# One attention and feed-forward block on one core: high parts, two factors and two subtractions on other engines, values in one run, a 128-wide transposition of the maxima, and new queue orders

## The chip, the cores and the metric

The kernel runs on one core of a Trainium2 chip. The metric is the device time of one execution in microseconds; the median of several runs counts. A core has TensorE (PE in the rows; PEld is its weight load, which can overlap a matmul), VectorE (DVE), ScalarE (ACT), GpSimd (POOL) and SyncE (SP), which here issues the transfers. Each engine works through its own queue in order, and the queues are tied by semaphores only.

## What is computed

128 sequences of 128 tokens with 256 features go through a cross-attention block (16 heads of 16 features, causal mask, keys and values from a second input) and then through a gated feed-forward block whose weights are ternary and whose activations are rounded to 8 bits by row.

```python
def _act_quant(x):
    scale = 127.0 / jnp.clip(jnp.max(jnp.abs(x), axis=-1, keepdims=True), 1e-05)
    xq = jnp.clip(jnp.round(x * scale), -128.0, 127.0) / scale
    ...
gate = jax.nn.silu(_bitlinear(x, w_gate))
up = _bitlinear(x, w_up)
return _bitlinear(gate * up, w_down)
...
x = x + jnp.tanh(g_xattn[0]) * xattn(_layernorm(x), ctx_1024, ctx_1024, ...)
x = x + jnp.tanh(g_ffn[0]) * ffn(_layernorm(x), ...)
```

## The kernel before

**Work and stages.** A tile is one sequence (128 rows). The loop `walk(body)` runs over pairs of tiles, i from -3 to 67, and each body has an even and an odd section. It is a software pipeline: in the section of tile t the attention of t, the output projection of t-1, the feed-forward of t-2 and its down projection of t-4 are at work, while the scores' row maxima are taken one tile ahead and the projections of Q, K and V are made two pairs ahead (K and V in even sections, Q in odd ones). The order on each engine is written out by hand, one `body` per engine; a call stands for a fixed group of instructions with its waits.

**Precision.** The projections work with 256-column f32r operands split into a high and a low part, `TERMS` being high·high, low·high, high·low. `inputs_t` transposes the inputs into PSUM (bank 5, `IN_T`); ScalarE copies them to `c_f` (context) or `x_f` (normed x); before, GpSimd's `input_hi` rounds that copy to the high part and `input_lo` subtracts to the low part, and `project_qk` on TensorE waits for both. Q and K are then split in three bf16 parts: ScalarE's `first_part`, a subtraction `rest` (before: GpSimd), ScalarE's `second_part`, GpSimd's `third_part`. SP's `stack` transfers spread these parts over partitions, `spread_q`, `spread_k` for the rough scores and `spread_q_all`, `spread_k_all` for the exact ones.

**Attention.** `rough(c, half)` makes scores for the row maxima in banks 0 and 1, `top` on VectorE reduces them, `split_max` on GpSimd makes two bf16 rows per head in `mx`, `max_t` on TensorE transposes `mx` into bank 0, ScalarE's `max_rows` copies that to `m_rows`, and SP sends the rows into `q_all`. `scores(c, half)` is followed by ScalarE's `exp`. `values(c, half)` multiplies: each of its 16 matmuls fills 32 columns of TensorE's array, at one of four places. Then ScalarE copies to `o_raw`, `out_natural` transposes, VectorE scales (`out_recip`, `out_scale`), `out_t` transposes again and is split in high (ScalarE) and low (VectorE) for `out_proj`.

**Feed-forward.** VectorE: `residual`, `second_stats`, `second_norm`; ScalarE: `centre`; VectorE: `row_top`, `row_scales`; GpSimd: `quantise`; TensorE: `quant_t`; ScalarE: `quant_t`; TensorE: `gate` and `up`, in two halves each; ScalarE: `tanh` with the factor `G_FACTOR`; VectorE: `gated_up`, `gated`, `hidden_top`, `hidden_scales`; GpSimd: `quantise_hidden`; SP: `hidden_t`; TensorE: `down`; VectorE: `result` with the factor `y_f`. The factors `G_FACTOR`, `H_OWN` and `y_f` are 128x1 operations of GpSimd before.

**Lines that matter below** (kernel before): L570 rough scores, L577 `max_t`, L591 exact scores, L603 `values`, L610 `out_natural`, L626 `out_proj`, L655 `project_qk`, L680 and L692 `gate` and `up`; L799 `exp`, L823 copy of the transposed inputs; L960 `gated`, L1006 `hidden_top`, L1039 a 128x2 step of the first layer norm; L1207 `input_lo`, L1213 `rest`.

Of the kernel before, what the change touches and what calls it, by code (L numbers as in the profile page):

```python
# [26 lines left out]
def flamingo_block(nc, x, ctx_in, g_x, g_f, wq, bq, wk, bk, wv, bv, wo, bo, w_gate, w_up, w_down, out):  # L27
# [21 lines left out]
    with es:  # L49
# [48 lines left out]
        mx = sb("mx", [P, MAX_ROWS, HPC, DC], BF16)  # L98
# [65 lines left out]
        with nc.Block() as block:  # L164
# [61 lines left out]
            def _(pool):  # L226
# [8 lines left out]
                nc.gpsimd.memset(ones_b[:, :], 1.0)  # L235
                nc.gpsimd.memset(zeros[:, :], 0.0).then_inc(zeroed, 1)
# [177 lines left out]
        MAX_T = bank(0).bitcast(BF16)[0:MAX_ROWS * HEADS, 0:P]  # L414
# [42 lines left out]
        with nc.Block() as block:  # L457

            @block.sync
            def _(sp):  # L460
# [58 lines left out]
                def body(i):  # L519
                    even = Section(i, 0)  # L520
                    odd = Section(i, 1)
                    odd_before = Section(i - 1, 1)
                    if even.spreads:
                        spread_q(even)
                    if odd_before.spreads:
                        spread_k_all(odd_before)
                    if even.ahead:
                        max_rows(even)
                    if even.flip:
                        hidden_t(even)  # L530
                    if even.down:
                        store(even)
                    if even.spreads:
                        spread_q_all(even)
# [4 lines left out]
                    if odd.ahead:  # L539
                        max_rows(odd)  # L540
                    if even.more:
                        load_ctx(even)
                    if odd.spreads:
                        spread_k(odd)
                    if odd.flip:
                        hidden_t(odd)

# [6 lines left out]
            def _(pe):  # L554
# [41 lines left out]
                def values(c, half):  # L596
# [4 lines left out]
                    for n in range(HPC * half, HPC * (half + 1)):  # L601
                        g, j = n // 4, n % 4
                        last = nc.tensor.matmul(B6[VW * j:VW * (j + 1), g * P:(g + 1) * P], v_sb[:, (c.t // 2) % 3, c.s, n, :],  # L603
                                                prob_t[:, n, :], start=True, stop=True)
                    last.then_inc(pv_mm[half], 1)
# [108 lines left out]
                def body(i):  # L714
# [5 lines left out]
                    if odd_before.outp:  # L720
                        out_t(odd_before)
                    if odd_before.ffn:
                        gate(odd_before, 0)
                    if even.ahead:
                        rough(even, 0)
                    if odd_before.ffn:
                        up(odd_before, 0)
                    if odd_before.outp:
                        out_proj(odd_before)
                    if odd_before.projects:  # L730
                        project_qk(odd_before)
                    if even.ahead:
                        rough(even, 1)
                    if even.attn:
                        scores(even, 0)
                    if odd_before.ffn:
                        up(odd_before, 1)
                        gate(odd_before, 1)
                    if odd_before.attn:
                        values(odd_before, 0)  # L740
                        values(odd_before, 1)
                    if odd_before.projects:
                        project_v(odd_before)
                    if even.ahead:
                        max_t(even)
                    if even.outp:
                        out_natural(even)
                    if even.projects:
                        inputs_t(even)
                    if even.attn:  # L750
                        scores(even, 1)
                    if even.ffn:
                        quant_t(even)
                    if even.down:
                        down(even)
                    if even.outp:
                        out_t(even)
                    if even.ffn:
                        gate(even, 0)
                    if odd.ahead:  # L760
                        rough(odd, 0)
                    if even.ffn:
                        up(even, 0)
                    if even.outp:
                        out_proj(even)
                    if even.projects:
                        project_qk(even)
                    if odd.ahead:
                        rough(odd, 1)
                    if even.ffn:  # L770
                        up(even, 1)
                    if even.attn:
                        values(even, 0)
                    if even.ffn:
                        gate(even, 1)
                    if even.attn:
                        values(even, 1)
                    if odd.attn:
                        scores(odd, 0)
                    if odd.ahead:  # L780
                        max_t(odd)
                    if odd.outp:
                        out_natural(odd)
                    if odd.down:
                        down(odd)
                    if odd.projects:
                        inputs_t(odd)
                    if odd.ffn:
                        quant_t(odd)
# [5 lines left out]
            def _(act):  # L795
# [6 lines left out]
                def max_rows(c):  # L802
# [3 lines left out]
                    nc.scalar.copy(m_rows[:, :], MAX_T).then_inc(m_cp, 1)  # L806
# [12 lines left out]
                def inputs_t(c):  # L819
# [3 lines left out]
                    nc.scalar.copy(dst[:, :], IN_T).then_inc(done, 2)  # L823

# [36 lines left out]

                def quant_t(c):
# [4 lines left out]
                def body(i):  # L867
# [3 lines left out]
                    if odd_before.attn:  # L871
# [432 lines left out]
```

## Time and profile before

| | before |
|---|---|
| median of 3 runs | 1551.51 us (1550.65 to 1551.83) |
| the profiled execution, whole time | 1554.63 us |
| its span | 1552.8 us |
| PE busy | 1475.0 us (95%) |
| DVE busy | 1265.4 us (81%) |
| POOL busy | 1241.8 us (80%) |
| ACT busy | 998.1 us (64%) |
| 16 DMA engines, queue of SP | 63.3% of the span |

The page's 40 slices show TensorE 9 of ten or more from the third slice to the next to last, at full granted clock. From about 107 to 1490 us the program repeats one pattern, a pair of tiles, every 22.53 us. Busy times of matmuls overlap (a matmul's end is modelled), so the step from one group's start to the next group's start is what a group costs; rows of the timeline are read that way here.

### The profile page before, as it was taken

What the parts mean: (1) busy time and instruction counts of PE and PEld (TensorE: products, weight loads), DVE (VectorE), ACT (ScalarE), POOL (GpSimd) and SP (SyncE); (2) the same over time, 40 slices, a digit from 0 to 9 for tenths busy, and PEclk for the clock granted to TensorE, in tenths of its full rate; (3) what the DMA queues carried; (4) which work ended last, traced back from release to release, by engine and by line L of the source; (5) the groups of instructions that cost most, each with busy time, mean ns of one, the idle gap of its engine ahead of it and who ended that gap; (6) DMA issues with size and microseconds to landing.
All of it is one profiled execution on the core that took longest, in us unless ns stands there. A gap on an engine that the chain in (4) does not pass through costs nothing.

```text
span 1552.8 us, 49004 instructions
## 1 busy us (share of the span) xinstructions
PE 1475.0 (95%) x16206; PEld 1184.5 (76%) x16206; DVE 1265.4 (81%) x2970; ACT 998.1 (64%) x1865; POOL 1241.8 (80%) x2131
## 2 busy tenths in 40 slices
PE   3489999999999999999999999999999999999995
PEld 2367888888787878888887888788787878888862
DVE  5148888888888888888888888888888888888885
ACT  2147677666766766676667667666766766676662
POOL 1368888888888888888888888888888888888853
PEclk9589999999999999999999999999999999999997
DMA  7346766666667666666676667667766666677641
GB/s 189 96 134 153 168 164 169 171 159 163 167 170 162 170 166 159 170 166 170 158 168 165 168 163 167 170 158 166 168 168 164 167 168 163 163 167 171 161 105 50
DMA packets 378309, 247.14 MB, mean 159 GB/s; under 512 B 177996, under 2 KB 377804, under 8 KB 378060
## 3 DMA queue, kind: packets, MB, share of 16 engines
q1 hardware_dynamic: 376780, 243.87, 63.3%
q8 instruction: 133, 2.18, 0.6%
q14 instruction: 116, 0.95, 0.2%
q10 hardware_dynamic: 1280, 0.14, 0.1%
HBM read 37.88 MB, written 16.78 MB: 35 GB/s over the span
## 4 chain that ended last, share of the span: by engine, by line
PE 90%; issue 3%; POOL 1%; DVE 1%; DMA 0%; ACT 0%; SPq 0%; POOLq 0%; DVEq 0%; ACTq 0%
PE psum L655 12%; PE psum L603 9%; PE psum L680 7%; PE psum L570 7%; PE psum L591 7%; PE psum L703 7%; PE psum L692 7%; PE psum L668 6%; PE psum L584 6%; PE psum L626 6%; PE psum L610 5%; PE psum L642 3%; PE psum L564 3%; PE psum L616 2%; PE psum L577 1%
## 5 line engine op out<-in xcount | busy, mean ns | idle before, releaser
L934 DVE TENSOR_REDUCE row_max<-psum 128x8 f32<-128x1024 f32 x256 | 313.5, 1225 | 32.1 <-PE psum L570 30.2
L813 ACT ACTIVATE th<-psum,sm 128x512 f32<-128x512 f32 x256 | 176.9, 691 | 171.7 <-issue 91.3
L799 ACT ACTIVATE prob_t<-psum 128x1024 f32<-128x1024 f32 x256 | 263.0, 1027 | 0.4 <-PE psum L591 0.4
L954 DVE SCALAR_TENSOR_TENSOR gu<-th,psum 128x512 f32<-128x512 f32 x256 | 174.4, 681 | 45.8 <-ACT th L813 40.0
L960 DVE TENSOR_TENSOR h<-gu,psum 128x512 f32<-128x512 f32 x256 | 171.0, 668 | 4.2 <-POOL hq L1178 0.3
L570 PE MATMUL psum<-k_rough,q_rough 128*128 128x128 bf16 x2048 | 158.0, 221 | 5.8 <-DMA q_rough<-q_t 5.8
L591 PEld LDWEIGHTS psum<-q_all,k_all 128*128 128x128 bf16 x2048 | 134.9, 97 | 35.8
L603 PEld LDWEIGHTS psum<-prob_t,v_sb 128*32 128x32 f32 x4096 | 100.2, 109 | 80.7 <-issue 80.6
L692 PE MATMUL psum<-wu_t,xq_t 128*128 128x512 f16 x512 | 153.2, 381 | 4.3 <-DVE gu L954 4.2
L591 PE MATMUL psum<-q_all,k_all 128*128 128x128 bf16 x2048 | 155.7, 219 | 0.0
L680 PE MATMUL psum<-wg_t,xq_t 128*128 128x512 f16 x512 | 153.9, 382 | 1.4 <-ACT xq_t L864 0.7
L1006 DVE TENSOR_REDUCE sm<-h 128x1 f32<-128x1024 f32 x128 | 154.9, 1210 | 0.2
L1178 POOL TENSOR_SCALAR hq<-h,sm 128x1024 f16<-128x1024 f32 x128 | 143.6, 1122 | 11.9
L603 PE MATMUL psum<-prob_t,v_sb 128*32 128x128 f32 x4096 | 151.4, 277 | 0.3 <-issue 0.3
L703 PE MATMUL psum<-wd_t,h_t 128*128 128x256 f16 x1024 | 135.2, 276 | 8.9 <-DMA h_t<-hq 8.9
L570 PEld LDWEIGHTS psum<-k_rough,q_rough 128*128 128x128 bf16 x2048 | 133.5, 99 | 6.3 <-issue 6.2
L626 PE MATMUL psum<-w_t,o_t 128*128 128x256 f32 x768 | 135.5, 312 | 0.7 <-DVE o_t L964 0.4
L831 ACT ACTIVATE k_f<-psum,bk_c 128x256 f32<-128x256 f32 x128 | 53.8, 471 | 120.7 <-PE psum L655 120.7
L584 PE MATMUL psum<-ident_b,causal 128*128 128x392 bf16 x512 | 127.5, 330 | 0.6 <-ACT prob_t L799 0.6
L626 PEld LDWEIGHTS psum<-w_t,o_t 128*128 128x128 f32 x768 | 109.2, 189 | 20.1 <-ACT o_t L817 2.3
L703 PEld LDWEIGHTS psum<-wd_t,h_t 128*128 128x128 f16 x1024 | 98.2, 99 | 21.2 <-issue 10.8
L655 PE MATMUL psum<-xn_t,w_t 128*128 128x256 f32 x768 | 107.7, 290 | 6.9 <-POOL xn_t L1207 5.0
(126 smaller groups left out, 3603.5 us busy)
## 6 DMA issues: line engine op xcount, KB each, us to landing
k_all<-k_t SPq DMA_DIRECT2D x384, 128.0 KB, 2.5
q_all<-q_t SPq DMA_DIRECT2D x384, 128.0 KB, 2.5
k_rough<-k_t SPq DMA_DIRECT2D x192, 128.0 KB, 3.4
q_rough<-q_t SPq DMA_DIRECT2D x192, 128.0 KB, 2.4
c_in<-in_ctx SPq DMA_DIRECT2D x64, 256.0 KB
x_in<-in_x SPq DMA_DIRECT2D x64, 256.0 KB
out<-y SPq DMA_DIRECT2D x128, 128.0 KB
q_all<-m_rows SPq DMA_DIRECT2D x128, 8.0 KB
```

Source lines behind the costliest of these rows:

```text
L570: last = nc.tensor.matmul(ROUGH_S[:, n * P:(n + 1) * P], q_rough[p % 2][:, n, half, s, :], k_rough[p % 2][:, n, half, s, :], start=False, ...
L584: nc.tensor.matmul(early, causal[:, :], ident_b[:, 0:MASK_COLS].unsqueeze(1).to_broadcast((P, 4, MASK_COLS)), start=True, stop=False, skip ...
L591: last = nc.tensor.matmul(S_T[:, n * P:(n + 1) * P], k_all[p % 2][:, n, half, s, :], q_all[p % 2][:, n, half, s, :], start=False, stop=n % ...
L603: last = nc.tensor.matmul(B6[VW * j:VW * (j + 1), g * P:(g + 1) * P], v_sb[:, (c.t // 2) % 3, c.s, n, :], prob_t[:, n, :], start=True, sto ...
L626: last = nc.tensor.matmul(XO_PS, o_t[:, a, ic, :], w_t[3][:, w, ic, :], start=n == 0, stop=n == 3 * DC - 1)
L655: last = nc.tensor.matmul(B6[:, oc * 2 * P:(oc + 1) * 2 * P], w_t[n_w][:, w, ic, oc * P:(oc + 1) * P], src[:, a, ic, :], start=n == 0, sto ...
L680: last = nc.tensor.matmul(GATE, xq_t[:, ic, :], wg_t[:, ic, half * HALF:(half + 1) * HALF], start=ic == 0, stop=ic == DC - 1)
L692: last = nc.tensor.matmul(UP, xq_t[:, ic, :], wu_t[:, ic, half * HALF:(half + 1) * HALF], start=ic == 0, stop=ic == DC - 1)
L703: nc.tensor.matmul(DOWN, h_t[:, c.t % 2, k, :], wd_t[:, k, :], start=k == 0, stop=False)
L799: nc.scalar.activation(prob_t[:, HPC * half:HPC * (half + 1), :].rearrange("p h q -> p (h q)"), S_T, ACT.Exp).then_inc(p_ok[half], 1)
L813: nc.scalar.activation(th[:, half, :], GATE, ACT.Tanh, scale=row(sm, c.s, G_FACTOR)).then_inc(th_ok[half], 1)
L934: nc.vector.tensor_reduce(out=row_max[:, HPC * half:HPC * (half + 1)], in_=ROUGH_S.rearrange("p (h k) -> p h k", k=P), axis=AX.X, op=ALU.m ...
```

## The change

- `mx` gets 8 rows for each of its 16 heads in place of 2 (128 columns in place of 32; the added ones stay zero), and `max_t` transposes all 128 columns; `m_rows` still takes the first 32 rows.
- `values` is one call for both halves; in even sections it was two, with `gate(even, 1)` between them.
- The high part of the transposed inputs is made by ScalarE straight from PSUM, behind its copy to `c_f` or `x_f`; `input_hi` of GpSimd is gone. `up(c, 0)`, which overwrites bank 5, waits for it.
- `rest` is made by VectorE, `G_FACTOR` and `y_f` by ScalarE (128x1 activations), `H_OWN` stays on GpSimd within `quantise`. GpSimd loses several waits that no longer order anything; VectorE's `row_scales` gets a wait on `gs_ok`.
- The bodies of all five queues are written in another order.

```diff
-        mx = sb("mx", [P, MAX_ROWS, HPC, DC], BF16)
+        mx = sb("mx", [P, STEP, HPC, DC], BF16)
...
+                nc.gpsimd.memset(mx[:, :, :, :].rearrange("p n x c -> p (n x c)"), 0.0)
...
-        MAX_T = bank(0).bitcast(BF16)[0:MAX_ROWS * HEADS, 0:P]
+        MAX_T = bank(0).bitcast(BF16)[:, 0:P]
...
-                    pe.wait_ge(p_ok[half], c.tile(0))
...
+                    for half in range(2):
+                        pe.wait_ge(p_ok[half], c.tile(0))
...
-                            pe.wait_ge(ctx_cp if c.s == 0 else xn_cp, c.pair(0))
+                            pe.wait_ge(ctx_hi if c.s == 0 else xn_hi, c.pair(0))
...
                     nc.scalar.copy(dst[:, :], IN_T).then_inc(done, 2)
+                    high, used, made_hi = (c_t, v_mm, ctx_hi) if c.s == 0 else (xn_t, q_mm, xn_hi)
+                    wait(act, used, c.pair(1))
+                    nc.scalar.copy(high[:, HI].rearrange("p c q -> p (c q)"), IN_T).then_inc(made_hi, 2)
...
+                def gate_factor(c):
+                    t = 1 - c.s
+                    act.wait_ge(x_scale_ok, c.tile(1))
+                    wait(act, th_ok[1], c.tile(3))
+                    nc.scalar.activation(row(sm, t, G_FACTOR), row(sm, t, X_SCALE), ACT.Identity, scale=cst[:, 0:1]).then_inc(gs_ok, 1)
...
+                def rest(c):
+                    whole, parts, ready, done = (k_f, k_t, k_p1, k_rest) if c.s == 0 else (q_f, q_t, q_p1, q_rest)
+                    dve.wait_ge(ready, c.pair(0))
+                    nc.vector.tensor_tensor(whole[:, :], whole[:, :], parts[:, 0].rearrange("p c s t -> p (c s t)"),
+                                            ALU.subtract).then_inc(done, 2)
...
-                def input_hi(c):
...
-                    for half in range(2):
-                        pool.wait_ge(s_max[half], t + 1)
+                    pool.wait_ge(s_max[1], t + 1)
```

TensorE, from the second `up` of an even section to the next tile's `out_natural`, before (32x128 marks matmuls of 32 columns; the line with `mx` is `max_t`):

```order
L692 MATMUL psum<-wu_t,xq_t 128x512 x2
L603 MATMUL psum<-prob_t,v_sb 32x128 x8
L680 MATMUL psum<-wg_t,xq_t 128x512 x2
L603 MATMUL psum<-prob_t,v_sb 32x128 x8
L584 MATMUL psum<-ident_b,causal 128x4x98 x2
L591 MATMUL psum<-q_all,k_all 128x128 x8
L577 MATMUL psum<-ident_b,mx 32x128
L610 MATMUL psum<-ident,o_raw 128x128 x4
```

The same place after the change:

```order
L695 MATMUL psum<-wu_t,xq_t 128x512 x2
L683 MATMUL psum<-wg_t,xq_t 128x512 x2
L606 MATMUL psum<-prob_t,v_sb 32x128 x16
L566 MATMUL psum<-causal,ident_b 128x4x48 x2
L572 MATMUL psum<-k_rough,q_rough 128x128 x8
L586 MATMUL psum<-ident_b,causal 128x4x98 x2
L593 MATMUL psum<-q_all,k_all 128x128 x8
L613 MATMUL psum<-ident,o_raw 128x128 x4
L645 MATMUL psum<-ident,xn 128x128 x4
L714 MATMUL psum<-ident,xq 128x128 x2
L579 MATMUL psum<-ident_b,mx 128x128
```

The two runs of 32-column matmuls are one, the odd tile's second rough scores stand behind it, and `max_t` has 128 columns. (This excerpt is from the start of the program, where `down` isn't at work yet; later it stands between L645 and L714.)

VectorE at the end of an even section, before (from `out_scale` of the odd section on, L947 writes `o_n`; L1006 is `hidden_top`, L1024 `result`, L964 the low part of `out_t`, L934 `top`):

```order
L947 TENSOR_TENSOR o_n<-psum,row_rcp 128x256
L1006 TENSOR_REDUCE sm<-h 128x1
L1024 SCALAR_TENSOR_TENSOR y<-psum,y_f,x 128x256
L964 TENSOR_TENSOR o_t<-psum,o_t 128x256
L1014 TENSOR_SCALAR sm<-sm 128x1
L1017 RECIPROCAL sm<-sm 128x1
L934 TENSOR_REDUCE row_max<-psum 128x8
```

And after:

```order
L955 TENSOR_REDUCE row_max<-psum 128x8
L981 TENSOR_TENSOR h<-gu,psum 128x512
L962 RECIPROCAL row_rcp<-psum 128x16
L968 TENSOR_TENSOR o_n<-psum,row_rcp 128x256
L1028 TENSOR_REDUCE sm<-h 128x1
L1067 TENSOR_TENSOR k_f<-k_f,k_t 128x512
L1046 SCALAR_TENSOR_TENSOR y<-psum,y_f,x 128x256
L985 TENSOR_TENSOR o_t<-psum,o_t 128x256
L1036 TENSOR_SCALAR sm<-sm 128x1
L1039 RECIPROCAL sm<-sm 128x1
L955 TENSOR_REDUCE row_max<-psum 128x8
```

The subtraction L1067 stands between `hidden_top` and the two steps on which TensorE's `out_proj` waits.

GpSimd around the low part of x (L1207, after: L1202), before:

```order
L1213 TENSOR_TENSOR k_f<-k_f,k_t 128x512
L1197 TENSOR_SCALAR xn_t<-x_f 128x512
L1207 TENSOR_TENSOR xn_t<-x_f,xn_t 128x512
L1166 TENSOR_SCALAR sm<-sm,cst 128x1
L1168 TENSOR_SCALAR sm<-sm,cst 128x1
L1174 TENSOR_SCALAR sm<-sm 128x1
L1178 TENSOR_SCALAR hq<-h,sm 128x1024
```

And after:

```order
L1216 TENSOR_SCALAR mx<-row_max 128x16
L1218 TENSOR_TENSOR mx<-row_max,mx 128x16
L1202 TENSOR_TENSOR xn_t<-x_f,xn_t 128x512
L1188 TENSOR_SCALAR sm<-sm 128x1
L1192 TENSOR_SCALAR hq<-h,sm 128x1024
```

The subtraction of K, the high part and two of the three 128x1 steps between are gone from this queue.

## Rows read from the trace of the kernel before

**Rows 1.** The page, part 1: busy time, share of the span, instructions

```profile
PE 1475.0 (95%) x16206; PEld 1184.5 (76%) x16206; DVE 1265.4 (81%) x2970; ACT 998.1 (64%) x1865; POOL 1241.8 (80%) x2131
```

**Rows 2.** Windows, one pair: length; PE, PEld, DVE, ACT, POOL busy; clock, DMA

```profile
783.59:806.12 22.53, 22.52 (x253) 18.22 (x252) 19.34 (x47) 15.42 (x29) 19.32 (x34) 1.00 0.66 161
```

**Rows 3.** Timeline of PE, runs of `values`: start us, length us, what

```profile
782.63 0.59 PE L692 MATMUL psum<-wu_t,xq_t 128*128 128x512 f16 x2
783.07 0.59 PE L680 MATMUL psum<-wg_t,xq_t 128*128 128x512 f16 x2
783.59 1.08 PE L603 MATMUL psum<-prob_t,v_sb 128*32 128x128 f32 x32
784.60 1.68 PE L668 MATMUL psum<-w_t,c_t 128*128 128x256 f32 x12
...
794.15 0.65 PE L603 MATMUL psum<-prob_t,v_sb 128*32 128x128 f32 x16
794.73 0.61 PE L680 MATMUL psum<-wg_t,xq_t 128*128 128x512 f16 x2
795.26 0.64 PE L603 MATMUL psum<-prob_t,v_sb 128*32 128x128 f32 x16
795.84 0.51 PE L584 MATMUL psum<-ident_b,causal 128*128 128x392 bf16 x2
```

**Rows 4.** The same timeline, around `max_t` and, to compare, around L711

```profile
787.64 0.61 PE L591 MATMUL psum<-q_all,k_all 128*128 128x128 bf16 x8
788.08 0.28 PE L711 MATMUL psum<-ident,xq 128*128 128x128 f16 x2
788.19 1.04 PE L703 MATMUL psum<-wd_t,h_t 128*128 128x256 f16 x8
...
796.18 0.61 PE L591 MATMUL psum<-q_all,k_all 128*128 128x128 bf16 x8
796.72 0.23 PE L577 MATMUL psum<-ident_b,mx 128*32 128x128 bf16 x1
796.88 0.66 PE L610 MATMUL psum<-ident,o_raw 128*128 128x128 f32 x4
```

**Rows 5.** Groups by line and shape: weight loads of L591 and L577

```profile
L591 PEld LDWEIGHTS psum<-q_all,k_all 128*128 128x128 bf16 x2048 | 134.9, 97 | 35.8
...
L577 PEld LDWEIGHTS psum<-ident_b,mx 128*32 128x32 bf16 x128 | 11.8, 92 | 18.2 <-POOL mx L1230 3.3
```

**Rows 6.** Timeline of PE, `out_proj` and `project_qk`, even and odd section

```profile
790.68 1.06 PE L626 MATMUL psum<-w_t,o_t 128*128 128x256 f32 x6
791.58 1.58 PE L655 MATMUL psum<-c_t,w_t 128*128 128x256 f32 x12
...
801.20 1.07 PE L626 MATMUL psum<-w_t,o_t 128*128 128x256 f32 x6
802.28 1.65 PE L655 MATMUL psum<-xn_t,w_t 128*128 128x256 f32 x12
```

**Rows 7.** Timeline of POOL: the low part of x in that pair

```profile
800.89 1.29 POOL L1207 TENSOR_TENSOR xn_t<-x_f,xn_t 128x512 fp32r<-128x512 f32 x1
```

**Rows 8.** Groups by line and shape: count, busy us, mean ns, idle before

```profile
L799 ACT ACTIVATE prob_t<-psum 128x1024 f32<-128x1024 f32 x256 | 263.0, 1027 | 0.4 <-PE psum L591 0.4
L960 DVE TENSOR_TENSOR h<-gu,psum 128x512 f32<-128x512 f32 x256 | 171.0, 668 | 4.2 <-POOL hq L1178 0.3
L1006 DVE TENSOR_REDUCE sm<-h 128x1 f32<-128x1024 f32 x128 | 154.9, 1210 | 0.2
L1178 POOL TENSOR_SCALAR hq<-h,sm 128x1024 f16<-128x1024 f32 x128 | 143.6, 1122 | 11.9
L1213 POOL TENSOR_TENSOR k_f<-k_f,k_t 128x512 f32<-128x512 f32 x64 | 74.2, 1160 | 6.5 <-ACT k_t L838 1.6
L823 ACT COPY x_f<-psum 128x512 f32<-128x512 f32 x64 | 37.2, 582 | 3.8 <-PE psum L642 3.5 <-issue 0.3
```

**Rows 9.** Timeline of DVE and of POOL near 60 us

```profile
60.81 0.83 DVE L1039 TENSOR_SCALAR ln<-mv 128x2 f32<-128x2 f32 x1
...
60.35 1.26 POOL L1207 TENSOR_TENSOR xn_t<-x_f,xn_t 128x512 fp32r<-128x512 f32 x1
```

**Rows 10.** Timeline of DVE: the same line L1039 in the steady stretch

```profile
787.46 0.17 DVE L1039 TENSOR_SCALAR ln<-mv 128x2 f32<-128x2 f32 x1
```

More of the change, by code:

```diff
@@ L782, in body @@
                     if odd.outp:
[L783 to L789, printed above, removed]
+                        out_t(odd)
                 walk(body)
@@ L1091, in body @@
-                    if odd_before.ffn:
-                        hidden_scales(odd_before)
-                    if odd.ahead:
-                        top(odd, 0)
-                    if even.outp:
-                        residual(even)
-                    if even.ffn:
-                        gated_up(even, 0)
-                    if even.outp:
-                        second_stats(even)
-                    if even.ffn:
-                        gated(even, 0)
-                    if even.outp:
-                        second_norm(even)
@@ L1105, in body @@
-                    if odd.ahead:
-                        top(odd, 1)
                     if even.outp:
@@ L1112, in body @@
                         row_scales(even)
-                    if odd.outp:
-                        out_recip(odd)
+                    if odd.ahead:
+                        top(odd, 1)
                     if even.ffn:
@@ L1117, in body @@
                     if odd.outp:
+                        out_recip(odd)
                         out_scale(odd)
+                    if even.ffn:
+                        hidden_top(even)
+                    if even.projects:
+                        rest(even)
+                    if odd.down:
+                        result(odd)
+                    if odd.outp:
+                        out_t(odd)
+                    if even.ffn:
+                        hidden_scales(even)
+                    if even_after.ahead:
+                        top(even_after, 0)
@@ new lines, in body @@
+                    if odd.ffn:
+                        gated_up(odd, 0)
+                        gated(odd, 0)
+                    if odd.outp:
+                        residual(odd)
+                    if even_after.ahead:
+                        top(even_after, 1)
+                    if odd.outp:
+                        second_stats(odd)
+                    if odd.projects:
+                        rest(odd)
+                    if odd.outp:
+                        second_norm(odd)
+                    if odd.ffn:
+                        gated_up(odd, 1)
@@ new lines, in body @@
+                    if even_after.down:
+                        result(even_after)
+                    if odd.ffn:
+                        hidden_top(odd)
+                        hidden_scales(odd)
+                    if even_after.outp:
+                        residual(even_after)
+                    if even_after.norm:
+                        first_norm(even_after)
+                    if even_after.outp:
+                        second_stats(even_after)
+                    if even_after.ffn:
+                        gated_up(even_after, 0)
+                        gated(even_after, 0)
```

296 lines of the change are left out of this document (118 added, 178 removed).

## The prediction

> **What bounds the kernel now.** I read the shares first: TensorE is busy 95% of the span, VectorE 81%, GpSimd 80%, ScalarE 64% [rows 1]. Averages hide stages, so I next took one pair of tiles in the steady stretch: 22.53 us long, TensorE busy 22.52 us of it at the full granted clock, VectorE 19.34, GpSimd 19.32, ScalarE 15.42 [rows 2]. TensorE is the bound and never visibly idle. But a busy matmul engine isn't one that does a matmul's work all the time: its modelled ends hide small losses. So the third view is its timeline, read from one group's start to the next. What the change can give is a shorter list of such steps; what it can cost is a wait of TensorE on another queue, above all on VectorE, which has 3.19 us to spare in a pair (22.53 - 19.34) and is given more.
>
> **Values in one run.** 32 matmuls of 32 columns in one run take 1.01 us (783.59 to 784.60), 16 take 0.58 us, and 0.58 us again for the second run, 1.16 us in two pieces [rows 3]. The step into such a run costs too: L692 before L680 takes 0.44 us, while the same size of group before a run of L603 takes 0.52 (783.07 to 783.59) and 0.53 us (794.73 to 795.26) [rows 3]. One run in place of two saves 0.15 + 0.09 = **0.24 us a pair**; the odd section already had one run.
>
> **The wide transposition.** Eight L591 matmuls before L711 take 0.44 us; before L577 they take 0.54 us, and L577 itself takes 0.16 us to the next group, while the two matmuls of L711, with as many moving columns each, take 0.11 us together, 0.055 each [rows 4]. So the 32-column `max_t` costs 0.10 us on entry and 0.105 us over its own work. With 128 columns it is a matmul like L711. Saved: 2 x 0.205 = **0.41 us a pair**. The weight load is the other side: 128 columns in place of 32. The rows give 92 ns for the load of L577 and 97 ns for L591's 128 columns [rows 5], and L711's loads don't lengthen its 0.055 us steps; I cost it at nothing, hidden under the matmuls ahead, with 0.10 us a piece as the upper bound if it weren't.
>
> These losses at both edges have a rule behind them: the Trainium skill, "TensorEngine Tiling (Array Packing)", section Key Properties, says that changing the tiling mode drains TensorE. Rows 3 and 4 agree, with about 0.2 us for a way in and out. Against the wide form speaks the Trainium skill, "TensorE: Matmul & The Clock Gate", section LDWEIGHTS: a load takes its column count over 1.2 GHz, by which 128 columns would cost an estimated 80 ns more than 32. By that rule the saving is 0.16 us a pair smaller. The rows disagree for this type (92 and 97 ns), and they decide.
>
> **High parts by ScalarE.** In the even section `out_proj` takes 0.90 us to the start of `project_qk` (790.68 to 791.58), in the odd one 1.08 us (801.20 to 802.28) [rows 6]. The low part of x on GpSimd ends at 800.89 + 1.29 = 802.18, a tenth before that start [rows 7]: TensorE waits 0.18 us there for GpSimd in each pair. GpSimd loses `input_hi`, two `rest` of 1.16 us and four 128x1 steps, and the high part now comes from ScalarE right behind its first copy, 0.58 us each [rows 8]. By my walk through the new order the odd low part is ready 1.2 us ahead of its use and the even one 0.15 us ahead. Saved: **0.18 us a pair**; bounds 0 and 0.25. ScalarE gets 2 x 0.58 us and four 128x1 activations, which no row shows (between 0 and the 0.58 us of a full copy; I take 0.2), 2 us on 15.42: 17.4 of some 22, no bound, though its tight steps are the copy of `max_rows` (0.2 us ahead of the next rough scores) and of `quant_t` (0.25 us ahead of `gate`).
>
> **Subtractions on VectorE.** Nothing here shows a VectorE operation with both inputs in SBUF at this size. Bounds: 0.58 us below (L960, as many elements, 0.67 us less the 0.09 us by which neighbours overlap), GpSimd's 1.16 us above [rows 8]; L960 is the nearer row, being of the same engine. I take 0.6 us: 1.2 us a pair, up to 2.3. It fits the 3.19 us spare, but only if VectorE no longer waits elsewhere, so the order counts. I walked its new queue with durations of the rows, TensorE laid out as a fixed list (21.7 us a pair). It keeps up, with some 1 us free before `top` of the even tile's second half, except at one place.
>
> **The place is the subtraction of K.** Let T be the end of the odd tile's second `top`. VectorE goes on with `gated` (0.58), `out_recip` and `out_scale` (0.6) and `hidden_top` (1.13 net) and reaches `rest` at T + 2.3. Meanwhile ScalarE has `exp` (1.03), then the x copy and the high part (0.58 each) [rows 8], and GpSimd starts the low part of x at about T + 1.7 and holds until T + 3.0 (1.29 us) [rows 7]. Do they disturb each other? The trace has one hint: L1039 on VectorE took 0.83 us at 60.81, to 61.64, while a GpSimd subtraction ran from 60.35 to 61.61; in the steady stretch, with GpSimd idle, it takes 0.17 us [rows 9, 10]. VectorE was held until GpSimd's operation ended. If the subtraction is held in the same way, it starts at T + 3.0; then 0.53, `result` 0.40 and the low part of `out_t` 0.42 with its hand-over end at T + 4.4 to 4.5, and TensorE's list has `out_proj` of the odd section at T + 3.9. That is a stall of **0 to 0.6 us a pair**, 0 where the subtraction isn't held or slips in first. I take 0.30, the middle: the hint is for another form, and a walk of ten steps is good to some tenths.
>
> The page that bears on it is "SBUF — State Buffer" of the Trainium skill, section Who interferes with whom: a VectorE instruction with two SBUF inputs contends with a GpSimd instruction that reads SBUF, and the second to issue is blocked until the first ends. By it the stall would be the full 0.5 to 0.6 us. Before the change no VectorE step had two SBUF inputs, so no row shows that form.
>
> **Other orders.** `out_proj` of the even section now follows short matmuls and no longer `up`, so that its first f32 weight load may show: 0 to 0.1 us, taken as 0.05. The transfers keep number and size; SP's queue moves `spread_q` to its end and the loads behind the stores, and every landing still leaves several us by the walk, so nothing. Filling and draining (some 110 us in all) have the same work: 0, give or take 3 us.
>
> **Sum.** A pair: -0.24 - 0.41 - 0.18 + 0.30 + 0.05 = -0.48 us, to 22.05 us. The steady stretch from 107 to 1490 us is 61.4 pairs, with the edges 62: -30 us. Against the profiled execution's own time of 1554.6 us (span 1552.8 and 1.8 around it) that is 1524.8; it stood 3.1 us over the median, so the forecast is **1522 us**.
>
> **Rivals.**
> - *No hold, or none that reaches TensorE* (chance 0.30): -0.83 to -0.9 a pair, period 21.65, -51 to -56 us: 1496 to 1500 us. For it: only one form of VectorE operation was ever held, and the queue has slack before `out_proj` of 0.1 us without a hold.
> - *Forecast*, period 21.9 to 22.2: 1512 to 1531 us, chance 0.42.
> - *The wide load costs as much as the switch* (0.09): the change doesn't give what it says at `max_t`; the 0.41 us are lost, 1522 + 25 = 1547 us. Against it: 92 and 97 ns [rows 5].
> - *A second hold makes it slower* (0.14). `first_norm` on VectorE (the held form, L1039) now stands right behind `hidden_scales` and `residual` of the even section; GpSimd's `hq` (1.12 us [rows 8]) starts off the same `hidden_scales`, and by the walk both start within 0.05 us. If `hq` is first, VectorE is held 1.0 us just ahead of `gated_up(even, 0)`, and `up(even, 1)` and `gate(even, 1)` wait about 0.5 us together. With the full 0.6 of the first hold: -0.78 + 0.6 + 0.5 = +0.3 a pair, 1570 us; with half the first, 1552. The point is a sum of stalls over 0.78 us.
> - 0.05 is left for a wait that I haven't seen, on either side.
>
> **Chances and range.** From 1494 (first rival's end) to 1550 us; outside are the second hold and part of the rest, under 0.2. A measurement can tell 0.2% (3.1 us) from no change. Faster by more: 0.30 + 0.42 + 0.08 = 0.80; within: 0.05; slower: 0.15.
>
> **What the profile after would show.** The step over L606 x32 near 1.01 us twice a pair and no x16; L579 to the next group 0.055 us; L626's follower in the odd section 0.9 us behind; `k_f` on VectorE with a mean near 0.6 us if free, above 1 us if held; a wait of `out_proj` (L629) on VectorE's `o_t` if the hold reaches TensorE; VectorE near 20.5 us a pair, GpSimd near 14.7. The prediction is wrong if TensorE's step into `max_t` stays above 0.5 us, or if TensorE waits on a transfer or on `m_rows`.

## The result and the profile after

| | before | after |
|---|---|---|
| median, us (4 runs each) | 1551.49 (1550.65 to 1551.83) | 1572.88 (1571.64 to 1575.07) |
| ratio, 95% interval | | 1.014 (1.0123 to 1.0158) |
| profiled execution: span | 1552.8 | 1569.6 |
| length of a pair, median of the trace | 22.54 | 22.84 |

The change makes the kernel 1.4% slower; the forecast was 1522 us and its range ended at 1550. Per pair of tiles it is +0.30 us where the sum had -0.48; by the medians of the runs, 21.4 us over 62 pairs, +0.35. Both ways of counting are used below. The usual pair is the median distance between two `project_v` groups (L668, L671) over the 54 to 60 pairs of a trace that start between 120 and 1400 us; before, 55 of 57 agree with it to 0.02 us, after, 43 of 56. The medians of the runs also hold the filling, the draining and the disturbed pairs.

First the page's shares, to be read beside [rows 1]:

```profile
PE 1455.6 (93%) x16206; PEld 1172.0 (75%) x16206; DVE 1425.5 (91%) x3098; ACT 1120.8 (71%) x2249; POOL 979.3 (62%) x1620
```

TensorE has the same 16206 matmuls and is busy 19 us less, in a span 17 us longer: it now waits openly. VectorE went from 81% to 91%, GpSimd from 80% to 62%. One pair, in the same view as [rows 2]:

```profile
784.47:807.31 22.84, 22.28 (x253) 18.05 (x253) 21.88 (x49) 17.33 (x36) 15.24 (x25) 1.00 0.71 164
```

The clock is the full one in both. ScalarE's 17.33 us is what the forecast named (17.4), and GpSimd's 15.24 is near it (14.7). VectorE's 21.88 is not (20.5): as the rows below show, two of its steps take 0.41 and 0.87 us longer than when nothing holds them, 1.28 us of the 1.38. Where TensorE waits, the list of waits says (engine, what, who was late: us, times, longest):

```profile
PE psum L695 <- DVE gu L975: 18.9, 65, 1.1
...
PE psum L629 <- DVE o_t L985: 13.1, 59, 0.9
```

Two waits, each about once a pair, both on VectorE. The timeline of TensorE shows them in place, beside what the change gained:

```profile
783.67 0.59 PE L695 MATMUL psum<-wu_t,xq_t 128*128 128x512 f16 x2
784.47 0.95 PE L629 MATMUL psum<-w_t,o_t 128*128 128x256 f32 x6 [0.21 <-DVE o_t L985]
785.26 1.56 PE L658 MATMUL psum<-xn_t,w_t 128*128 128x256 f32 x12
...
788.24 1.08 PE L606 MATMUL psum<-prob_t,v_sb 128*32 128x128 f32 x32
789.25 1.69 PE L671 MATMUL psum<-w_t,c_t 128*128 128x256 f32 x12
...
791.21 0.22 PE L579 MATMUL psum<-ident_b,mx 128*128 128x128 bf16 x1
791.27 0.49 PE L586 MATMUL psum<-ident_b,causal 128*128 128x392 bf16 x2
...
797.80 0.61 PE L572 MATMUL psum<-k_rough,q_rough 128*128 128x128 bf16 x8
798.65 0.60 PE L695 MATMUL psum<-wu_t,xq_t 128*128 128x512 f16 x2 [0.23 <-DVE gu L975]
799.37 0.61 PE L683 MATMUL psum<-wg_t,xq_t 128*128 128x512 f16 x2
```

The gains are there. Values are one run of 32 (788.24 to 789.25, 1.01 us), `max_t` takes 0.06 us to the next group instead of the 0.16 of [rows 4] (0.12 us the other time in the pair, 804.29 to 804.41), and `out_proj` (L629) is followed by L658 after 0.79 us instead of the 1.08 of [rows 6]. The losses are two. The step L695 to L629 is 0.80 us; in the version e3 below, where nothing waits there, it is 0.24: **0.56 us**. The steps L572 to L695 and L695 to L683 are 0.85 and 0.72 us, in e3 0.44 and 0.44: **0.69 us**. The medians over all pairs are the same to 0.01 us.

What is late stands in the other two queues. VectorE first, the same window:

```profile
795.96 0.42 DVE L993 TENSOR_TENSOR x<-psum,xb 128x256 f32<-128x256 f32 x1
796.30 0.24 DVE L1059 BATCH_NORM_AGGREGATE mv<-st 128x2 f32<-128x6 f32 x2
796.57 1.04 DVE L1061 TENSOR_SCALAR ln<-mv 128x2 f32<-128x2 f32 x1
797.52 0.16 DVE L1062 TENSOR_SCALAR ln<-mv 128x2 f32<-128x2 f32 x1
...
797.93 0.66 DVE L975 SCALAR_TENSOR_TENSOR gu<-th,psum 128x512 f32<-128x512 f32 x1
...
804.27 1.21 DVE L1028 TENSOR_REDUCE sm<-h 128x1 f32<-128x1024 f32 x1
805.40 1.08 DVE L1067 TENSOR_TENSOR k_f<-k_f,k_t 128x512 f32<-128x512 f32 x1
806.40 0.47 DVE L1046 SCALAR_TENSOR_TENSOR y<-psum,y_f,x 128x256 f32<-128x256 f32 x1
806.80 0.41 DVE L985 TENSOR_TENSOR o_t<-psum,o_t 128x256 fp32r<-128x256 f32 x1
```

And GpSimd:

```profile
789.52 0.62 POOL L1218 TENSOR_TENSOR mx<-row_max,mx 128x16 bf16<-128x16 f32 x1
...
796.47 1.12 POOL L1192 TENSOR_SCALAR hq<-h,sm 128x1024 f16<-128x1024 f32 x1
...
804.66 1.27 POOL L1202 TENSOR_TENSOR xn_t<-x_f,xn_t 128x512 fp32r<-128x512 f32 x1 [0.83 <-ACT xn_t L824]
```

Read each line's start plus length. `hq` runs to 796.47 + 1.12 = 797.59; L1061 of `first_norm`, two columns of one elementwise step, begins 0.10 us after it, and ends at 796.57 + 1.04 = 797.61, just behind it. In 59 of the 64 executions of L1061 it is so: it ends 0.02 to 0.03 us behind `hq`. In [rows 10] the same step takes 0.17 us. `gu` follows at 797.93, and TensorE's `up` (L695) needs it. The low part of x (L1202) runs to 805.93, and the subtraction of K, started inside it at 805.40, ends at 806.48 after 1.08 us. The same form is the subtraction of Q, which meets nothing of that length. It is so over the whole run (ns min/median/max):

```profile
L1067 DVE TENSOR_TENSOR k_f<-k_f,k_t x64: 968/1084/1419, 62.3 to 1491.9; 128x512 f32<-128x512 f32 x64
L1067 DVE TENSOR_TENSOR q_f<-q_f,q_t x64: 672/674/693, 67.1 to 1498.8; 128x512 f32<-128x512 f32 x64
...
L1061 DVE TENSOR_SCALAR ln<-mv x64: 170/1039/1068, 54.0 to 1483.1; 128x2 f32<-128x2 f32 x64
...
L1218 POOL TENSOR_TENSOR mx<-row_max,mx x128: 214/222/622, 78.8 to 1520.0; 128x16 bf16<-128x16 f32 x128
```

K's fastest of 64 is slower than Q's slowest; L1061 was held in the median pair. The last line and the first of GpSimd's rows show the reverse: L1218 usually takes 0.22 us, but 0.62 at 789.52, ending at 790.14, beside VectorE's subtraction of Q (789.39 to 790.06); 62 of its 128 executions take over 0.5 us. For a VectorE instruction with two SBUF inputs, as the two subtractions are, that is the rule of the Trainium skill, "SBUF — State Buffer", section Who interferes with whom: it contends with a GpSimd instruction that reads SBUF, and the second of the two to issue is blocked until the first ends. The trace agrees, with 1.08 against 0.67 us. L1061 has one input, so the rule on two inputs isn't about it; that it is held is read from the rows.

Not every VectorE step that meets GpSimd is held. `hidden_top` (L1028), a reduction of 1024 columns in SBUF, overlaps one of GpSimd's two low-part subtractions (L1198, L1202) 121 times; its median there is 1208 ns, and before the change it took 1210 [rows 8].

### The profile page after: what moved, and what is told of

The parts are those of the page before. It is cut to its first block and busy times, and to the rows that moved or that the text cites. A ratio compares the mean times of both kernels' runs of the same rounds, so it can differ in the third digit from the quotient of the medians.

```text
span 1569.6 us, 48495 instructions
## 1 busy us (share of the span) xinstructions
PE 1455.6 (93%) x16206; PEld 1172.0 (75%) x16206; DVE 1425.5 (91%) x3098; ACT 1120.8 (71%) x2249; POOL 979.3 (62%) x1620
## 5 line engine op out<-in xcount | busy, mean ns | idle before, releaser
L981 DVE TENSOR_TENSOR h<-gu,psum 128x512 f32<-128x512 f32 x256 | 174.6, 682 | 5.2 <-POOL hq L1192 0.7
L695 PE MATMUL psum<-wu_t,xq_t 128*128 128x512 f16 x512 | 153.6, 382 | 19.0 <-DVE gu L975 18.9
L683 PE MATMUL psum<-wg_t,xq_t 128*128 128x512 f16 x512 | 153.9, 382 | 8.8 <-DVE h L981 1.2
L572 PE MATMUL psum<-k_rough,q_rough 128*128 128x128 bf16 x2048 | 156.6, 219 | 0.0
L1028 DVE TENSOR_REDUCE sm<-h 128x1 f32<-128x1024 f32 x128 | 154.7, 1208 | 0.1
L606 PEld LDWEIGHTS psum<-prob_t,v_sb 128*32 128x32 f32 x4096 | 104.1, 109 | 54.4 <-issue 54.4
L606 PE MATMUL psum<-prob_t,v_sb 128*32 128x128 f32 x4096 | 138.4, 276 | 0.7 <-issue 0.7
L629 PE MATMUL psum<-w_t,o_t 128*128 128x256 f32 x768 | 121.8, 294 | 13.7 <-DVE o_t L985 13.1
L572 PEld LDWEIGHTS psum<-k_rough,q_rough 128*128 128x128 bf16 x2048 | 132.4, 98 | 0.0
L629 PEld LDWEIGHTS psum<-w_t,o_t 128*128 128x128 f32 x768 | 99.3, 189 | 42.7 <-issue 42.2
L832 ACT ACTIVATE q_f<-psum,bq_c 128x256 f32<-128x256 f32 x128 | 53.6, 469 | 97.2 <-PE psum L658 97.2
L1198 POOL TENSOR_TENSOR c_t<-c_f,c_t 128x512 fp32r<-128x512 f32 x64 | 82.3, 1287 | 61.9 <-ACT c_t L824 61.9
L658 PE MATMUL psum<-c_t,w_t 128*128 128x256 f32 x768 | 113.6, 298 | 7.5 <-POOL c_t L1198 7.5
```

Of the source, the lines that this page charges most:

```text
L572: last = nc.tensor.matmul(ROUGH_S[:, n * P:(n + 1) * P], q_rough[p % 2][:, n, half, s, :], k_rough[p % 2][:, n, half, s, :], start=False, ...
L629: last = nc.tensor.matmul(XO_PS, o_t[:, a, ic, :], w_t[3][:, w, ic, :], start=n == 0, stop=n == 3 * DC - 1)
L683: last = nc.tensor.matmul(GATE, xq_t[:, ic, :], wg_t[:, ic, half * HALF:(half + 1) * HALF], start=ic == 0, stop=ic == DC - 1)
L695: last = nc.tensor.matmul(UP, xq_t[:, ic, :], wu_t[:, ic, half * HALF:(half + 1) * HALF], start=ic == 0, stop=ic == DC - 1)
L981: nc.vector.tensor_tensor(h[:, half, :], gu[:, half, :], GATE, ALU.mult).then_inc(h_ok[half], 1)
L1028: nc.vector.tensor_reduce(out=row(sm, c.s, H_MAX), in_=h[:, :, :].rearrange("p a b -> p (a b)"), axis=AX.X, op=ALU.max, apply_absolute_val ...
```

## The experiments

**The theories.** H: two holds, one at each wait of TensorE, are the whole loss, and each can be repaired by itself. L: VectorE was simply given too much (21.88 of 22.84 us), so a repair at one place moves the wait to another. The first three runs repair the second place, the first, and both, without taking a byte of work from VectorE; the fourth takes the work away instead.

**e1_norm: the second hold.** Two 128x2 steps become four of 128x1, the only held form changed for one that I had never seen held.

```diff
-                    nc.vector.tensor_scalar(ln1[:, :, 0], mv1[:, :, 0], -1.0, None, ALU.mult)
-                    nc.vector.tensor_scalar(ln1[:, :, 1], mv1[:, :, 1], LN_EPS, None, ALU.add).then_inc(ln1_sm, 2)
+                    for s in range(2):
+                        nc.vector.tensor_scalar(ln1[:, s, 0:1], mv1[:, s, 0:1], -1.0, None, ALU.mult)
+                    for s in range(2):
+                        nc.vector.tensor_scalar(ln1[:, s, 1:2], mv1[:, s, 1:2], LN_EPS, None, ALU.add).then_inc(ln1_sm, 1)
```

> Changed kernel, with the two 128x2 steps of first_norm on VectorE (L1061, L1062) written as four 128x1 steps; the rest is as after the change. Theory H (VectorE is held by GpSimd's running operation): a 128x1 step was never held in the trace, so the 1.04 us of L1061 fall to about 0.15 and VectorE gets 0.87 us a pair back, less about 0.15 for two more steps; period 22.84 to about 22.1 us, 1573 to about 1527 us. Theory L (VectorE simply has 1.2 us more work a pair and no room): two more instructions, so the same or up to 0.5% slower, 1573 to 1580 us.

Measured: 1535.49 us, ratio to before 0.9896 (0.9879 to 0.9912); 37.4 us less than after, 0.60 a pair. H is right in kind; the time is 9 us short of it. The usual pair is 22.15 us, 0.69 less than after and near the 22.1 expected; the rest of what is missing lies in disturbed pairs (up to 22.7 us) and outside the steady stretch. The subtraction of K stays held here, with a median of 1152 ns.

**e2_krest: the first hold.** The subtraction of K stands behind the two steps that TensorE's `out_proj` waits for.

```diff
-                    if even.projects:
-                        rest(even)
                     if odd.down:
                         result(odd)
                     if odd.outp:
                         out_t(odd)
+                    if even.projects:
+                        rest(even)
```

> Changed kernel, with the subtraction of K on VectorE moved behind result(odd) and out_t(odd), some 0.8 us later, when GpSimd has ended its low part of x. Theory H: the subtraction takes 0.67 in place of 1.08 us and out_t no longer stands behind it; about 0.4 us a pair, 1573 to about 1547 us, with L1061 still at 1.04 us. Theory L: same work, same time, 1570 to 1576 us.

Measured: 1546.21 us, 0.9959 (0.9944 to 0.9974); 26.7 us less than after, 0.43 a pair, as H had it. The usual pair is 22.38 us, 0.46 less than after. The two lines of VectorE:

```profile
L1061 DVE TENSOR_SCALAR ln<-mv x64: 169/1040/1044, 53.9 to 1458.1; 128x2 f32<-128x2 f32 x64
...
L1067 DVE TENSOR_TENSOR k_f<-k_f,k_t x64: 679/682/1419, 62.2 to 1467.6; 128x512 f32<-128x512 f32 x64
```

The subtraction is free at its new place, the other step is held as before. Both the hold and the step's own 0.67 us left the path here, so this run doesn't price the hold apart from the place. The rows give an estimate: of the 0.56 us, 1.08 - 0.67 = 0.41 is hold and 0.15 the place.

**e3_both.** Both edits together.

> Both edits, the 128x1 steps and the later subtraction of K. Theory H: no hold is left, VectorE near 20.7 us busy a pair, TensorE is the bound again at its list of 21.6 to 21.9 us; 1573 to 1500 to 1515 us, and faster than the kernel before (1551). Theory L: 1573 to 1580 us.

Measured: 1508.99 us, 0.9722 (0.9706 to 0.9737): 63.9 us less than after, against 37.4 + 26.7 = 64.1 for the two alone. Its undisturbed pairs (21 of 59) take 21.61 us, 1.23 less than after; the others are longer, some by a wait of `down` for `h_t`, and the median is 21.76. VectorE, around the same place (and, behind it, the stretch from 500 to 1000 us in the view of windows):

```profile
789.58 0.24 DVE L1059 BATCH_NORM_AGGREGATE mv<-st 128x2 f32<-128x6 f32 x2
789.85 0.21 DVE L1062 TENSOR_SCALAR ln<-mv 128x1 f32<-128x1 f32 x2
789.98 0.20 DVE L1064 TENSOR_SCALAR ln<-mv 128x1 f32<-128x1 f32 x2
790.10 0.42 DVE L998 BATCH_NORM_STATS2 st<-x 128x6 f32<-128x256 f32 x1
790.43 0.67 DVE L975 SCALAR_TENSOR_TENSOR gu<-th,psum 128x512 f32<-128x512 f32 x1
```

```profile
500.00:1000.00 500.00, 497.76 (x5784) 416.23 (x5786) 475.48 (x1146) 397.61 (x804) 348.90 (x573) 1.00 0.72 172
```

GpSimd's `hq` ran here from 789.75 to 790.87, and the four 128x1 steps went through inside it in 0.33 us together. With no work taken away, VectorE busy 475.5 of 500 us doesn't keep TensorE from being busy 497.8. L is out as the main cause.

**e5_poolrest: take the load away.** Both subtractions go back to GpSimd (K behind the low part of x, Q behind the third part), `first_norm` as in after.

> Changed kernel with both subtractions back on GpSimd (K behind the low part of x, Q behind the third part of K). Theory H: one of the two holds goes with the subtraction of K, and 1.3 us of VectorE's work with both; L1061 may stay held. VectorE is no bound, TensorE's list of 21.6 to 21.9 us shows up to the stall that L1061 makes (0.3 us): 1505 to 1530 us. Theory L: VectorE back at the work it had before, 1500 to 1515 us, without regard to L1061.

Measured: 1545.49 us, 0.9957 (0.9942 to 0.9972). Both expectations missed: I had priced what L1061 alone holds up at 0.3 us a pair. The rows show the miss:

```profile
783.44 0.61 PE L572 MATMUL psum<-k_rough,q_rough 128*128 128x128 bf16 x8
784.27 0.60 PE L695 MATMUL psum<-wu_t,xq_t 128*128 128x512 f16 x2 [0.23 <-DVE gu L975]
784.99 0.60 PE L683 MATMUL psum<-wg_t,xq_t 128*128 128x512 f16 x2
```

```profile
L1061 DVE TENSOR_SCALAR ln<-mv x64: 168/1040/1043, 53.9 to 1455.8; 128x2 f32<-128x2 f32 x64
```

The held step has the same median, 1040 ns, and costs TensorE 0.83 - 0.44 = 0.39 and 0.72 - 0.44 = 0.28 us at its two steps, as in after. Both queues start off the same `hidden_scales`, so less load leaves their meeting as it was. The result equals e2's, and so does the usual pair, 22.38 us: taking the subtraction off VectorE is worth no more than moving it down by two steps.

**e7_poolrest_norm.** e5 with the 128x1 steps of e1; if the held step is what was left in e5, this reaches e3.

> Changed kernel with both subtractions on GpSimd and the 128x1 steps of first_norm. With the subtractions on GpSimd alone it took 1545 us, of which theory H puts 0.75 to 1.0 us a pair to the hold of L1061: here 1495 to 1510 us. Rival: the 1545 us come from GpSimd's longer queue or from the new orders, and the 128x1 steps change nothing: 1540 to 1550 us.

Measured: 1508.44 us, 0.9708 (0.9686 to 0.973), within the noise of e3. The undisturbed pairs take 21.61 us in both. VectorE is busy 451.6 of 500 us here, e3's 475.5, for the same time: the load is worth nothing that these runs can tell.

**The gains, one by one, on the kernel before.** b1_wide has only the wide `mx` and `max_t`, b2_vals only the values in one run, b3_widevals both.

```diff
-        mx = sb("mx", [P, MAX_ROWS, HPC, DC], BF16)
+        mx = sb("mx", [P, STEP, HPC, DC], BF16)
...
-        MAX_T = bank(0).bitcast(BF16)[0:MAX_ROWS * HEADS, 0:P]
+        MAX_T = bank(0).bitcast(BF16)[:, 0:P]
```

> The kernel before with the 128-column transposition of the maxima alone (mx with 8 rows a head, MAX_T over all 128 partitions), every order as before. Theory S (leaving and entering the 32-column form costs TensorE about 0.1 us each way): 0.41 us a pair less, 62 pairs: 25 us, 1552 to about 1527 us; L577 to the next group 0.06 in place of 0.16 us. Rival (the step is the transposition's own latency or a wait on mx, or the wide load costs as much): 1547 to 1555 us.

```diff
-                    if even.attn:
-                        values(even, 0)
                     if even.ffn:
                         gate(even, 1)
                     if even.attn:
+                        values(even, 0)
                         values(even, 1)
```

> The kernel before with gate(even, 1) put ahead of values(even, 0) and values(even, 1), so that the 32 matmuls stand in one run. Theory S: 0.24 us a pair, 15 us, 1552 to about 1537 us. Rival (VectorE's reading of gate or the earlier wait on h_ok gives it back): 1548 to 1556 us.

> Both edits on the kernel before. Theory S: they add, 0.65 us a pair, 40 us, about 1512 us, if no other engine becomes the bound: VectorE is busy 19.3 us of a 21.9 us pair. Rival: GpSimd (19.3 us busy) or a hand-over takes part of it back, 1520 to 1535 us.

Measured: 1528.33 us, 0.9846 (0.9825 to 0.9867); 1538.76 us, 0.9915 (0.99 to 0.9931); 1514.52 us, 0.9759 (0.9739 to 0.9779). Against the 1551.5 of before that is 23.2, 12.7 and 37.0 us, or 0.37, 0.20 and 0.60 a pair; the sum had 0.41, 0.24 and 0.65. (The kernel before, run again beside each set of experiments, gave 1551.7 to 1553.9 us, so a difference of 2 us between two sets says nothing.) The usual pair gives more: 22.07, 22.30 and 21.82 us against 22.54, or 0.47, 0.24 and 0.72. In the trace of b1 the first such group starts at 112.2 us where it started at 109.1 before, so some 3 us of the gain are lost ahead of it in that execution; why, the runs don't show. In b1, TensorE's timeline:

```profile
785.70 0.61 PE L592 MATMUL psum<-q_all,k_all 128*128 128x128 bf16 x8
786.14 0.22 PE L578 MATMUL psum<-ident_b,mx 128*128 128x128 bf16 x1
786.20 0.63 PE L611 MATMUL psum<-ident,o_raw 128*128 128x128 f32 x4
```

The step into it is 0.44 us (0.54 in [rows 4]) and its own 0.06 (0.16). The group behind it gains too, which the sum had left out: `out_natural` takes 0.44 and 0.46 us where it took 0.49 (medians).

**e4_narrow.** After, with `mx` and `max_t` back at 32 columns: what is the wide form worth where TensorE waits anyway?

> Changed kernel with max_t narrow again (32 columns). On the kernel before, the wide form was worth 23 us. If VectorE's queue with its two holds sets the pair of 22.84 us, TensorE's 0.41 us are mostly hidden: 1573 to 1580 us. If TensorE's list set it, 1573 + 23 = about 1596 us.

Measured: 1580.73 us, 1.018 (1.0162 to 1.0198): 7.9 us over after (6 us by the ratios), where the same edit on the kernel before is worth 23.2. The usual pair is 23.07 us, 0.23 over after, where it is worth 0.47 before. Half to two thirds of a shorter list of matmuls is lost in this kernel, in which the matmuls behind it wait for VectorE.

**b6_hi: the high parts alone.** b3, with the high parts by ScalarE as in the change, `up(c, 0)` waiting for it, and GpSimd's `input_hi` gone.

```diff
                     nc.scalar.copy(dst[:, :], IN_T).then_inc(done, 2)
+                    nc.scalar.copy(high[:, HI].rearrange("p c q -> p (c q)"), IN_T).then_inc(made_hi, 2)
...
-                        input_hi(odd)
```

> The kernel before with the wide transposition, the values in one run, and the high parts of the inputs made by ScalarE from PSUM behind its copy; subtractions, factors and all other orders as before. If the 0.18 us wait of the odd project_qk on GpSimd's low part is real and goes with input_hi, 11 us less than the 1514.5 us of the two edits alone: about 1503 us. Rival: ScalarE's second pass over bank 5 delays its next steps (quant_t, max_rows) as much as it saves: 1512 to 1525 us.

Measured: 1515.49 us, 0.9752 (0.9736 to 0.9769): no gain over b3, as the rival said. The wait of `project_qk` is gone: it starts 0.89 us behind `out_proj` where it was 1.07 in b3, and it takes 1.41 us itself in place of 1.49 (medians), 0.27 us together. But another wait has come, in TensorE's and in ScalarE's timeline:

```profile
804.01 0.59 PE L681 MATMUL psum<-wg_t,xq_t 128*128 128x512 f16 x2
804.74 0.34 PE L565 MATMUL psum<-causal,ident_b 128*128 128x192 bf16 x2
```

```profile
803.48 0.58 ACT L823 COPY x_f<-psum 128x512 f32<-128x512 f32 x1
803.95 0.60 ACT L826 CAST xn_t<-psum 128x512 fp32r<-128x512 f32 x1
804.43 0.26 ACT L806 COPY m_rows<-psum 32x128 bf16<-32x128 bf16 x1
```

The new 0.60 us cast stands ahead of the copy of `m_rows`, for which the rough scores wait: 0.73 us into them instead of 0.43. The usual pair is 21.86 us.

**b7_rows.** b6, with `max_rows(odd)` ahead of `inputs_t(odd)` on ScalarE.

> The kernel before with the wide transposition, the values in one run, the high parts by ScalarE, and ScalarE's copy of max_rows(odd) ahead of its two copies of inputs_t(odd). Without the last edit it took 1515.5 us, and the odd rough scores waited for m_rows behind those copies: the step from gate to L565 was 0.73 in place of 0.43 us in each pair. If that wait is what ate the gain of the high parts, 0.3 us a pair or 18 us less: 1495 to 1500 us, the fastest of all here. Rival: the copy was only one of several late steps on ScalarE and another takes its place (quant_t, the low part of x): 1506 to 1516 us.

Measured: 1511.29 us, 0.9733 (0.9714 to 0.9752; 1506.56 to 1514.6 in 5 runs): 3 to 4 us under b3 and b6, where 15 to 20 were expected, and the intervals of the ratios touch. The wait for `m_rows` is gone and most pairs take 21.68 us, 0.18 less than in b6 where 0.30 was expected. The rest goes as the rival said, to another late step: ScalarE's copy to `o_t` stands behind its two copies of x, as in b6, and TensorE now arrives before it. In the odd section `out_proj` starts 0.46 us behind `up` instead of 0.24 (758.25 to 758.71), and 0.10 of that comes back in the step behind it. Besides, in some pairs the load of the next inputs is late for VectorE (13 times, 18.0 us in all):

```profile
783.61 0.75 DVE L1034 BATCH_NORM_STATS2 st<-x_in 128x6 f32<-128x256 f32 x2 [1.52 <-DMA x_in<-in_x]
```

**e8_hid.** In e3, `down` waits for the transposed `h_t` 22 times (16.8 us). e8 is e3 with SyncE's `hidden_t(even)` put ahead of `spread_k_all(odd_before)`.

```diff
-                    if odd_before.spreads:
-                        spread_k_all(odd_before)
                     if even.flip:
                         hidden_t(even)
+                    if odd_before.spreads:
+                        spread_k_all(odd_before)
```

> Both repairs (128x1 steps, later subtraction of K) and hidden_t(even) ahead of spread_k_all(odd_before) in SP's queue. With the repairs alone down (L706) waited for h_t 0.35 us in some pairs, 16.8 us over all. If the six k_all transfers ahead of it are the cause, 1509 to about 1500 us; if GpSimd's hq is what is late, no change, 1506 to 1512 us.

Measured: 1635.42 us, 1.0533 (1.051 to 1.0556), missed badly. The waits of SyncE's queue and of TensorE:

```profile
SPq L518 <- POOL hq L1194: 280.1, 66, 8.7
```

```profile
PE psum L566 <- ACT m_rows L804: 69.6, 62, 2.4
PE psum L706 <- DMA h_t<-hq: 47.7, 49, 6.9
```

SyncE now stands at `hq` 4.2 us in every pair (27.2 us in 8 waits in e3), with the transfers of K's spread queued behind it. TensorE's waits for `h_t` grew from 16.8 to 47.7 us instead of going, and the rough scores wait for `m_rows` in nearly every pair (69.6 us; 0.6 in e3). The cause of e3's own 22 waits stays open.

## Why the prediction was wrong

**The step that failed** is the sum's "+0.30" for holds, twice: the first hold was taken at the middle of its bounds, and the second was left out of the sum as a rival with a chance of 0.14. By the runs a pair goes like this:

| term, us a pair | forecast | usual pair of the traces | medians of the runs over 62 pairs |
|---|---|---|---|
| values in one run | -0.24 | -0.24 (b2) | -0.20 |
| wide `max_t` | -0.41 | -0.47 (b1); both together -0.72 (b3) | -0.37; both -0.60 |
| wait for the low part of x | -0.18 | -0.27 (steps of b6 against b3) | not measured apart |
| first f32 load of `out_proj` | +0.05 | +0.05 (steps of e3 against b3) | not measured apart |
| first hold | +0.30 | +0.46 (e2) | +0.43 |
| second hold | 0 | +0.69 (e1); both together +1.23 (e3) | +0.60; both +1.03 |
| sum | -0.48 | +0.29; measured +0.30 | measured +0.35 |

The sum of the third column takes the values marked "both". The last column can't be added up: two of its terms weren't run apart, and the waits of `down` in e3 and a filling that differs by some us from kernel to kernel are in it.

- *Values in one run; the wide transposition*: right. In the usual pair the first has its size and the second is 0.06 us over it, for the group behind `max_t`; over the whole program each gives 10 to 15% less than forecast. The weight load of 128 columns costs nothing that shows. Here the Trainium skill ("TensorE: Matmul & The Clock Gate", section LDWEIGHTS), by which the gain would have been 0.16 us a pair smaller, isn't borne out: b1's 0.37 stands nearer to 0.41 than to 0.25, and its 0.47 in the usual pair is over both.
- *High parts by ScalarE*: the 0.18 us at `project_qk` went as said, and 0.09 us inside it that the sum hadn't seen. b6 shows that on the order of before the same edit gives it back through `m_rows`; the text had named that copy as 0.2 us ahead and "tight", and in the new order it holds.
- *Subtractions on VectorE*: a free one takes 0.67 us (0.6 was taken, between 0.58 and 1.16). The load fitted, as forecast: e3 and e7 show that, and their undisturbed pairs of 21.61 us are the 21.65 of the first rival. (That rival's -0.83 leaves out the +0.05 of the sum, which has nothing to do with a hold; with it, it is -0.78.)
- *The place is the subtraction of K*: the mechanism was seen, from one pair of lines in [rows 9]. It was held 0.41 us and the stall is 0.56, in the walk's bounds of 0 to 0.6 and at their upper end. That figure has some luck in it: with T at 803.14 in the pair shown, `o_t` is done at T + 4.1 and TensorE's list gets there at T + 3.6, each 0.3 us sooner than walked, and the difference stays. I took the middle because "the hint is for another form"; that was no evidence for a free pass. The reading of the hint was loose too: GpSimd wasn't idle at the free L1039 of [rows 10], a 128x1 step of its ran from 787.57 to 787.84; what was absent is a long one.
- *A second hold*: this rival is what happened. It said that `hq` and `first_norm` start within 0.05 us; `hq` starts 0.10 us earlier in the pair shown, and the median of L1061 over 64 is a held one. It priced the whole case at 1570 us (0.6 + 0.5 of holds), and it is 1573; the mechanism was right, but so near a figure is luck, since the holds cost 0.13 us more in the usual pair and the gains were 0.16 larger. The form that would be held was the one that [rows 9] shows held. Two steps released by the same event met here in nearly every pair, with `hq` 0.10 us ahead in 55 of 64, and a walk good to some tenths can't tell 0.05 us apart: the chance belonged near a half, and with it a time above before.
- *The part of a stall that costs nothing*: `out_proj` to `project_qk` takes 0.79 us behind the wait and 0.90 in e3. That the wait hides the first weight load is the likely cause and isn't shown. 0.56 - 0.11 = 0.45 us is left of the stall; e2 has 0.46 in the usual pair and 0.43 by the medians.
- *The first f32 load*: in b3 `up`, `out_proj` and `project_qk` of the even section take 0.24, 0.90 and 1.42 us. In e3 the scores before `out_proj` take 0.42 in place of 0.44, `out_proj` 0.79, and `up` and `project_qk` 0.26 and 1.59: 0.05 us more, as taken.
- *What the profile after would show*: the runs of values, `max_t`, `k_f` over 1 us as the sign of a hold, and the wait of L629 on `o_t` came as written. The wait of L695 on `gu`, the larger one, isn't in that list.

The best of these is not the change but e3 or e7, 1509 and 1508 us, 2.8 and 2.9% under before. Of the 43 to 45 us that they gain, b3 gives 37 by two edits in few lines.

## What to carry to other kernels

When an elementwise step moves to VectorE, list for each of VectorE's steps with two SBUF inputs, and for `tensor_scalar` steps of more than one column in SBUF, what GpSimd runs at that moment, and price a meeting at the rest of GpSimd's instruction; where both are released by one event, count it in full, or order them apart. A repair can be as small as one line: another shape (128x1 for 128x2) or two steps later in the queue. And measure the gains alone on the old order first: b3 gave nearly all of what the large change could give. Last, read more than one pair: one pair of e5 has a step of 1.20 us where its median is 0.84.

## What the runs showed of the hardware

- The form decides: with `hq` running, the 128x2 step of VectorE takes 1039 ns and ends within 0.03 us of `hq`'s end; four 128x1 steps of the same work go through at 150 and 144 ns each (medians of 128, at most 156, in e3). A reduction of 1024 columns in SBUF isn't lengthened by GpSimd's subtraction (1208 ns).
- The hold works both ways: GpSimd's 128x16 step took 622 ns instead of 222 beside a VectorE subtraction, in 62 of 128 cases.
- Two lone 32-column matmuls among 128-column ones cost 0.47 us in the usual pair and 0.37 by the medians (b1), and zeros that fill their weights to 128 columns take this away; the loads of 92 and 97 ns in [rows 5] had left an extra cost open.
